# Sandwich transformer layer on eight cores: row sums in the other bank, block products spread over the tiles, first value chunk as plain products, value product one tile behind

**Profile.** How to read it: one execution, slowest core, us unless ns; L and a number is a source line. 1 busy time by engine, 2 the same in 40 slices (tenths; PEclk the granted TensorE clock), 3 DMA queues, 4 the chain that set the end, 5 groups by cost and what they waited for, 6 DMA issues and landing times.

```text
span 3050.6 us, 45928 instructions; the slowest of 8 cores (3026.7 to 3050.6 us)
## 1 busy us (share of the span) xinstructions
PE 2793.5 (92%) x15040; PEld 1436.6 (47%) x15040; DVE 1689.5 (55%) x2464; ACT 1112.7 (36%) x1669; POOL 44.1 (1%) x85
## 2 busy tenths in 40 slices
PE   2989999999999999999768799999999998999996
PEld 1467477487734443443224344444444443344442
DVE  5455555554356656655455756576676665434343
ACT  2222232232267777777662423333333331000003
POOL 0000000000000000000000000000000000000000
PEclk9999999999999999999989899999999999999998
DMA  7695696655522332331533554464464575754457
GB/s 195 169 205 139 160 231 187 183 164 132 139 66 53 83 91 46 90 91 55 106 79 125 144 106 87 86 139 86 86 141 85 107 156 90 183 111 92 81 135 244
DMA packets 69474, 377.45 MB, mean 124 GB/s; under 512 B 8704, under 2 KB 8704, under 8 KB 43520
## 3 DMA queue, kind: packets, MB, share of 16 engines
q0 software_dynamic: 12176, 152.05, 28.5%
q1 hardware_dynamic: 57072, 222.47, 23.4%
HBM read 435.25 MB, written 81.85 MB: 170 GB/s over the span
## 4 chain that ended last, share of the span: by engine, by line
PE 77%; DMA 9%; DVE 7%; issue 4%; ACT 3%; DVEq 0%; ACTq 0%; SPq 0%; POOL 0%; POOLq 0%
PE ps L769 25%; PE ps L580 18%; PE ps L834 12%; PE ps L718 6%; PE ps L640 6%; PE ps L683 5%; PE ps L730 2%; ACT P L946 2%; DMA hre<-hd 1%; DMA xe<-x_all 1%; DMA raw<-wkb 1%; DMA wv_bf<-raw 1%; DMA raw<-wvb 1%; PE ps L779 1%; DMA wk_bf<-raw 1%
## 5 line engine op out<-in xcount | busy, mean ns | idle before, releaser
L946 ACT ACTIVATE P<-ps 128x1024 bf16<-128x1024 f32 x512 | 522.6, 1026 | 195.4 <-PE ps L640 164.2
L718 PE MATMUL ps<-P,VB 128*128 128x512 bf16 x1024 | 308.8, 383 | 60.3 <-ACT P L946 48.0
L769 PE MATMUL ps<-YB,uraw 128*128 128x512 bf16 x1536 | 342.6, 379 | 0.0
L1241 DVE TENSOR_TENSOR R<-P,P 128x1024 bf16<-128x1024 bf16 x256 | 176.5, 690 | 262.3 <-ACT P L946 258.7
L907 ACT COPY sc<-ps 128x256 f32<-128x256 f32 (+1 forms) x270 | 117.2, 434 | 535.1 <-PE ps L580 530.1
L1011 ACT COPY us<-ps 128x512 f32<-128x512 f32 x192 | 112.5, 586 | 448.8 <-PE ps L769 448.8
L1351 DVE TENSOR_TENSOR us<-ps,us 128x512 f32<-128x512 f32 x192 | 130.9, 689 | 210.7 <-ACT us L1011 112.6
L769 PEld LDWEIGHTS ps<-YB,uraw 128*128 128x128 bf16 x1536 | 150.5, 98 | 181.4 <-issue 0.8
L640 PE MATMUL ps<-QT,km 128*128 128x512 bf16 x768 | 234.0, 387 | 1.2 <-DVE K L1163 1.2
L769 PE MATMUL ps<-YT,uS 128*128 128x512 bf16 x1024 | 231.5, 379 | 1.6 <-DVE YT L1128 1.6
L834 PE MATMUL ps<-comb,hre 128*128 128x512 bf16 x896 | 214.8, 388 | 15.0 <-DMA hre<-hd 12.1
(11 more groups left out here) (150 smaller groups left out, 3808.2 us busy)
## 6 DMA issues: line engine op xcount, KB each, us to landing
uraw<-w POOLq DMA_DIRECT2D x32, 2048.0 KB, 15.8
draw<-w2b POOLq DMA_DIRECT2D x16, 2048.0 KB, 15.6
xf<-x_all SPq DMA_DIRECT2D x28, 1024.0 KB, 15.6
raw<-wvb POOLq DMA_DIRECT2D x8, 2048.0 KB, 18.7
vd<-stg SPq DMA_DIRECT2D x16, 1024.0 KB, 7.6
raw<-wk_bf SPq DMA_DIRECT2D x8, 2048.0 KB, 13.2
raw<-wv_bf SPq DMA_DIRECT2D x8, 2048.0 KB, 13.6
VB<-vd SPq DMA_DIRECT2D x16, 1024.0 KB, 10.7
```

Of the source, the lines that this page charges most:

```text
L718: last = e.matmul(bank(4 + hh), VB[h % 2][:, t * 128:(t + 1) * 128], P[m % 4][:, hh * 512:(hh + 1) * 512], start=(t == 0), stop=(t == TAU ...
L769: last = e.matmul(bank(b), left, token_part(p, YB, YT, kj, 0, 512), start=(p in ("P1", "P2", "P7") and kj == 0), stop=(kj == 7), skip_grou ...
L946: e.activation(P[m % 4][:, :], ps[m % 2][:, :], AF.Exp, bias=EXP_SHIFT, scale=EXP_SCALE).then_inc(s_exp, 1)
L1241: e.tensor_tensor(dst[:, :], P[m % 4][:, :], P[(m + 1) % 4][:, :], ALU.add).then_inc(s_pair, 1)
```

**Timings so far.**

| | before |
|---|---|
| time, median of 3 runs | 3052.6 us (3052.36 to 3053.15) |
| the profiled execution's own time | 3052.48 us |
| its span (slowest of 8 cores; the others 3026.7 and up) | 3050.6 us |
| TensorE matmul busy | 2793.5 us, 92% |
| VectorE busy | 1689.5 us, 55% |
| ScalarE busy | 1112.7 us, 36% |
| granted TensorE clock, mean of each core | 0.976 to 0.980 |

**Reference program.**

```python
def layer(x):
    x = x + layernorm(attention(layernorm(x)))
    return x + layernorm(ffn(layernorm(x)))

def attention(h):                    # the four ring steps see the same k and v
    q, k, v = h @ wq.T + bq, h @ wk.T + bk, h @ wv.T + bv    # split in 16 heads
    return softmax(q @ k.T / sqrt(128)) @ v @ wo.T + bo      # row by row, per head

def ffn(h):                          # hidden size 8192
    hidden = silu(h @ W1.T) * (h @ W3.T)
    return fwht(hidden) @ W2.T       # normalised Walsh-Hadamard transform
```

**Patch.**

- The value products of chunk 0 for the core's own rows leave the list of chunks. They are made as 16 plain products for each tile of 128 rows, right behind the transposes of the next tile, in banks 0 to 3. Their weights are loaded first, into `raw[1]`; the first key chunk's load waits for the sixth x buffer, the second one's for the last plain product. VectorE takes the statistics of tile m + 1 ahead of normalising tile m.
- The block products are spread over all 32 tiles of a head (`WEAVE`): P7 is cut in two around P5, and P4 is one matmul in each of eight tiles.
- The row sums go to bank 7, at tile 10 of the next head in place of tile 29, the reciprocal and the normalising follow in the same head.
- `values` of a tile is issued one tile later. The copies of the output half and of the last block product move to match.
- Wo is turned to bf16 in DRAM in 16 pieces during heads 1 to 8, and then loaded in 16 pieces during heads 14 and 15. The last head's row sums come between the second and third column group of the output projection.

```diff
-CHUNKS = ([(n, kind, i) for n in range(3) for kind in "kv" for i in range(4)]
+CHUNKS = ([(n, kind, i) for n in range(3) for kind in "kv" for i in range(4) if (n, kind, i) != (0, "v", 0)]
...
-    ORDER = ("P1", "P2", "P6", "P7", "P5", "P3", "P4")
+    WEAVE = ([("P1", (2 * k, 2 * k + 1)) for k in range(4)] + [("P2", (2 * k, 2 * k + 1)) for k in range(4)]
+             + [("P6", (2 * k, 2 * k + 1)) for k in range(4)] + [("P7", (0, 1)), ("P7", (2, 3))]
+             + [("P5", (2 * k, 2 * k + 1)) for k in range(4)] + [("P7", (4, 5)), ("P7", (6, 7))]
+             + [("P3", (2 * k, 2 * k + 1)) for k in range(4)] + [("P4", (k,)) for k in range(8)])
...
 # gpsimd
+                e.dma_start(out=raw[1][:, :], in_=wvb[0]).then_inc(s_rawv, 16)
                 for c, (n, kind, i) in enumerate(CHUNKS):
+                    if c == 0:
+                        e.wait_ge(s_x[5], 16)
+                    if c == 1:
+                        e.wait_ge(s_vp, 8)
...
+                    if b < 10:
+                        for z in range(4):
+                            e.wait_ge(s_sc, TAU * (b - 1) + 16 * z)
+                            e.dma_start(out=wo_bf[b // 2 - 1, :, z * 2048:(z + 1) * 2048],
+                                        in_=wob[b // 2 - 1, :, z * 2048:(z + 1) * 2048]).then_inc(s_wc, 16)
...
                 for c in range(4):
-                    e.dma_start(out=Wo[:, c * 8192:(c + 1) * 8192], in_=wob[c]).then_inc(s_wo[c], 16)
+                    for z in range(4):
+                        e.wait_ge(s_sc, TAU * 14 + 4 * (4 * c + z))
+                        e.dma_start(out=Wo[:, c * 8192 + z * 2048:c * 8192 + (z + 1) * 2048],
+                                    in_=wo_bf[c, :, z * 2048:(z + 1) * 2048]).then_inc(s_wo[c], 16)
...
 # tensor
+                def plain_values(m):
+                    e.wait_ge(s_tev, 4 * (m + 1))
+                    if m >= 4:
+                        e.wait_ge(s_vpe, m - 3)
+                    w = raw[1].ap().rearrange("p (f j n) -> p j f n", f=2, j=16)
+                    for j in range(16):
+                        last = e.matmul(bank(m % 4).rearrange("p (f n) -> p f n", f=2),
+                                        XB[0][:, j * SP + m * 128:j * SP + (m + 1) * 128], w[:, j], start=(j == 0), stop=(j == 15))
+                    last.then_inc(s_vp, 1)
+
                 for m in range(8):
                     x_transposes(m)
+                    if m == 1:
+                        e.wait_ge(s_rawv, 16)
+                    if m >= 1:
+                        plain_values(m - 1)
+                plain_values(7)
...
-                            if b > 1:
-                                e.wait_ge(s_rc, b - 1)
...
                         elif p == "P7":
                             e.wait_ge(s_bS, 4 * b + 3)
                             e.wait_ge(s_be, 3 * b + 1)
+                            if b > 0:
+                                e.wait_ge(s_rc, b)
...
                 def row_sums(h):
                     e.wait_ge(s_tree, 14 * (h + 1))
-                    e.wait_ge(s_bc, 4 * min(h + 2, NB))
+                    if h + 1 < NB:
+                        e.wait_ge(s_be, 3 * (h + 1) + 1)
+                    else:
+                        e.wait_ge(s_be, 3 * NB)
...
-                            last = e.matmul(bank(6)[:, s:s + 1], src[:, s, :], sb_ones[:, 0:1],
+                            last = e.matmul(bank(7)[:, s:s + 1], src[:, s, :], sb_ones[:, 0:1],
...
+                scores(0)
+                for m in range(NH * TAU):
+                    h, t = divmod(m, TAU)
+                    if m + 1 < NH * TAU:
+                        scores(m + 1)
+                    if h < NB:
+                        woven(h, t)
+                    if t == 10 and h >= 1:
+                        row_sums(h - 1)
+                    if m >= 1:
+                        values(m - 1)
+                values(NH * TAU - 1)
...
                         for c in range(4):
-                            e.wait_ge(s_wo[c], 16)
+                            if c == 2:
+                                row_sums(NH - 1)
+                            e.wait_ge(s_wo[c], 16 * 4)
                             output_part(0, c, range(NH - 1))
...
 # scalar
-                    if t == 0 and h >= 1:
+                    if t == 1 and h >= 1:
                         e.wait_ge(s_pv, TAU * h)
...
-                    if h < NB and t in (5, 13, 21):
-                        j, p = {5: (0, 1), 13: (1, 3), 21: (2, 5)}[t]
+                    if h < NB and t in (5, 13, 19):
+                        j, p = {5: (0, 1), 13: (1, 3), 19: (2, 4)}[t]
...
-                    if h < NB and t == 28:
+                    if h < NB and t == 25:
...
 # vector
+                x_stats(0)
                 for m in range(8):
-                    x_stats(m)
+                    if m < 7:
+                        x_stats(m + 1)
                     x_norm(m)
...
-                        if i == 0 and h >= 1:
-                            out_half(h - 1)
...
                             fold(ra, rb)
+                            if i == 15:
+                                out_half(h)
                             fold(f, ra)
...
-                        if i == 4 and h < NB:
+                        if i == 3 and h < NB:
                             block_total(h, 0)
-                        if i == 5 and h >= 2:
-                            normalise(h - 2)
+                        if i == 4 and h >= 1:
+                            recip(h - 1)
...
-                        if i == 15 and h >= 1:
-                            recip(h - 1)
+                        if i == 13 and h >= 1:
+                            normalise(h - 1)
```

More of the change, by code:

```diff
@@ L86, in build_program @@
     wv_bf = nc.dram_tensor("wv_bf", [4, 128, 8192], BF16).ap()
+    wo_bf = nc.dram_tensor("wo_bf", [4, 128, 8192], BF16).ap()
     kd = nc.dram_tensor("kd", [NH, 128, 3072], BF16).ap()
@@ L247, in build_program @@
         s_xn = sem("s_xn")
+        s_rawv = sem("s_rawv")
+        s_vp = sem("s_vp")
+        s_vpe = sem("s_vpe")
+        s_stv = sem("s_stv")
         s_tp = sem("s_tp")
@@ L275, in build_program @@
         s_nrm = sem("s_nrm")
+        s_wc = sem("s_wc")
         s_wo = [sem(f"s_wo{i}") for i in range(4)]
@@ L382, in _ @@
                     e.dma_start(out=qraw[1][:, :], in_=wqb[b // 2 + 1]).then_inc(s_rq, 16)
+                    if b < 10:
[3 more added lines that the diff above has]
+                                        in_=wob[b // 2 - 1, :, z * 2048:(z + 1) * 2048]).then_inc(s_wc, 16)
+                e.wait_ge(s_wc, 16 * 16)
                 e.wait_ge(s_pj, 7 * NB)
@@ L420, in _ @@
                     load_x(m)
+                e.wait_ge(s_vpe, 8)
+                e.dma_start(out=vd[0:4, :, 0:SP].rearrange("h p k -> p h k"),
+                            in_=stg[1].ap().rearrange("p (h k) -> p h k", h=4)).then_inc(s_stv, 16)
                 norms = {1: [0], 2: [1], 3: [2], 4: [3, 4], 5: [5, 6], 6: [7]}
@@ L463, in _ @@
                 store_done(e, NC - 2)
+                e.wait_ge(s_stv, 16)
                 for h in range(2):
@@ L589, in _ @@
                             e.wait_ge(s_cp, CP * (d - 1) + 7 + w)
+                        else:
+                            e.wait_ge(s_vpe, 5 + 2 * w)
                         product("P1", w, 2 * w)
@@ L593, in _ @@
                             e.wait_ge(s_ev, EV * (d - 1) + 5 + w)
+                        else:
+                            e.wait_ge(s_vpe, 6 + 2 * w)
                         product("P2", w, 2 * w + 1)
@@ L644, in woven @@
                 def woven(b, t):
[L646 to L651, removed]
+                    p, steps = WEAVE[t]
+                    if steps[0] == 0:
                         if p == "P1":
@@ L681, in woven @@
                     dst = bank(7 if p in ("P2", "P7", "P4") else 6)
-                    for kj in (2 * part, 2 * part + 1):
+                    for kj in steps:
                         last = e.matmul(dst, weight_part(p, rw, sw, kj, 128, 0), token_part(p, XB[1], T, kj, 0, 512),
                                         start=(p in ("P1", "P2", "P7") and kj == 0), stop=(kj == 7),
-                                            skip_group_check=p in JOINS)
-                    if part == 3:
+                                        skip_group_check=p in JOINS)
+                    if steps[-1] == 7:
                         last.then_inc(s_pj, 1)
@@ L697, in row_sums, with values @@
                         for s in range(8):
-                            last = e.matmul(bank(6)[:, s:s + 1], src[:, s, :], sb_ones[:, 0:1],
+                            last = e.matmul(bank(7)[:, s:s + 1], src[:, s, :], sb_ones[:, 0:1],
                                             start=(f == 0 and s == 0), stop=(f == 1 and s == 7))
                     last.then_inc(s_rs, 1)
-                scores(0)
-                for m in range(NH * TAU):
+                def values(m):
```

(31 more changed lines are left out.)

**After the run.** Faster: a run takes 4.1% less time than it did.

| | before | after |
|---|---|---|
| time, median of 4 runs | 3052.9 us | 2927.0 us (2923.6 to 2931.4) |
| ratio | | 0.9587, 95% interval 0.9570 to 0.9603 |
| the profiled execution's own time | 3052.5 us | 2925.9 us |
| spans of the cores | 3026.7 to 3050.6 us | 2907.5 to 2924.4 us |
| TensorE matmul busy, share of the span | 2793.5 us, 92% | 2749.4 us, 94% |

A forecast was written before the change was run, and what follows sets the result against it. TensorE was taken to bound the kernel where the change acts, except at the x arrival and the end of attention. Start 28, woven heads 39 and last two heads 53 us make 120: 3052.6 to 2933 us, between 2912 and 2965.

The forecast's parts named there:

- The start, 28 us: Start of the kernel: one value chunk's two block passes leave the chain of waits, its plain products fill TensorE's waits; 28 us saved.
- the later load of the second key weights: Start: the weight load of the second key chunk moves behind the plain products and may cost some us.
- The woven heads, 39 us: Attention, 14 heads with block products: 42.2 us a head instead of 45, 39 us saved in all.
- border wait: At a woven head's border: VectorE copies the output half only after three adds, charged 1.3 us.
- That the row sums' place made the wait of 2.2 us: Each head's start: the 2.2 us wait for the reciprocal goes, as bank 6 no longer holds the sums.
- That the four tiles without a block matmul count: Woven heads: the four tiles without a block step go, as part of the fall from 45 to 42.2 us a head.
- The last two heads, 53 us: End of attention: values one tile behind and Wo already bf16 in small pieces bring 124 us to 71, 53 us less.
- That the new Wo copies stretch the reciprocal's trip: Way to slower: trip of about 41 us stalls each of eight heads 19 us, 152 in all, ending near 3085 us; slower 0.03.

**Why the prediction was right, and where it was off.**

I had forecast 120 us less, 2933 us; it is 126 us less, 2927 us. The main cause of the measured gain is attention, 100 of the 124 us by which the mean core is shorter, and in it three waits of TensorE: for the reciprocal of the row sums at each head's start, for exponentials where a tile has few or no block matmuls, and for a reciprocal on its way through DRAM beside the Wo load. Taking one remedy away at a time made attention longer by 47.5 us (row sums back in bank 6 at tile 29), 41.0 us (the value product in its own tile) and 23.4 us (Wo loaded at once from float32). The waits also cost clock: behind them TensorE ran at its lower level for a while, and some 22 us of attention's gain, counted on one core, are matmuls that run at full clock again. The other cause is the start, 28.4 us when it alone was put back. The forecast came this near in part by luck: attention gave 100 us where I had counted 92, and the stages behind it, which I had counted at nothing, came out 6 us longer.

- **The start, 28 us.** Near, but not by the sum that I gave. Two block passes leave the chain of waits, and scores began 29.5 us sooner (mean of the cores). But of the 28.1 us of the two passes 1.8 are transposes that stay, as I had said myself, so the passes give 26 and not 28. What I gave no number makes up for it. The plain products keep TensorE busy up to the first key chunk, which therefore starts at full clock and takes 24.3 us in place of 26.3. The wait for the fourth key chunk's weights fell from 4.9 to 2.3 us in the mean, but that looks like chance: it is 0 to 9 us from core to core before and 0 to 7 after. Against this, the later load of the second key weights, which I had feared, does cost something: from the start of the second key chunk to that of the third it took 24.2 us on every core before and 26.0 in the mean after, and 24.2 again when the start alone was put back. The plain products themselves, 128 large matmuls, lay in TensorE's idle time: the first key chunk began at 74.3 us against 73.7 in the mean.
- **The woven heads, 39 us.** This is the term that was mis-sized: on core 0 the first fourteen heads, which hold the block products, went from 639.2 to 588.5 us, 50.7 us less. I had taken one head's 44.96 us for all. Five of them take 46.5 to 46.7 us, about 8 us in all: after the stall at the head's border TensorE runs some matmul pairs in 1.06 us in place of 0.59, at the 1.2 GHz level and not at 2.4 (the granted clock reads 0.57 from 1035 to 1039 us, in the rows below). And a changed head takes 41.87 us where I had forecast 42.2, 4.6 us over the fourteen; its border wait is 0.8 us where I had charged 1.3. This is the half-clock stretch of the kernel before at a head's border, from the timeline of TensorE on core 0:

```profile
1033.92 0.59 PE L683 MATMUL ps<-XB,qraw 128*128 128x512 bf16 x2 [2.23 <-DVE sb_rc L1228]
1034.69 0.59 PE L718 MATMUL ps<-P,VB 128*128 128x512 bf16 x2 [0.18 <-issue]
1035.12 0.90 PE L640 MATMUL ps<-QT,km 128*128 128x512 bf16 x2
1035.81 1.06 PE L683 MATMUL ps<-XB,qraw 128*128 128x512 bf16 x2
1036.66 1.06 PE L718 MATMUL ps<-P,VB 128*128 128x512 bf16 x2
```

- **That the row sums' place made the wait of 2.2 us.** Shown: with the sums back in bank 6 at tile 29 the wait returned, 2.7 us in twelve heads, and attention grew by 47.5 us. In the program the next block product may not write bank 6 before the reciprocal has read it, and the reciprocal stood behind the head's last adds on VectorE. That the bank by itself is the cause is argued from this guard; no run has the sums in bank 6 at tile 10. The Trainium skill says, in "PSUM — Partial Sum Buffer", section "PSUM bank collisions raise a hardware error", that two engines are to be kept apart by bank and group of partitions and not by address; by that rule eight columns of sums block the whole bank. The trace shows what such a guard can cost, 2.2 us a head; a collision itself is shown by no run here.
- **That the four tiles without a block matmul count.** Off: with values one tile behind, taking block matmuls out of these tiles again cost 2.8 us in all. Before the change four such tiles took 4.8 us, as the value product had to wait for its own tile's exponential; with values one tile behind they take 3.9 us, the exponentials' own time.
- **The last two heads, 53 us.** Right in the difference: 119.4 to 67.5 us on core 0, 51.9 less. Both ends were 4 us or so too high, 124 and 71; the first because their start was reckoned with 44.96 us a head, so that part of the woven heads' time was counted here. About 25 us are the Wo load (with the old load alone put back these heads took 92.7 us), about 15 the value product one tile late (82.2 us without it), and about 13 the row sums' place (80.8 us with it as before).
- **That the new Wo copies stretch the reciprocal's trip.** The way to slower that I named did not happen. The woven heads, eight of which hold copies of Wo to bf16 through DRAM, take 41.9 to 42.2 us each from the second on, and the reciprocal's store took at most 3.7 us beside the copies. The old load does stretch it: with it put back the trip took 42 us and the stall was 24 us. The Trainium skill says in "DMA: Bandwidth & Descriptors", section "Queues, rings and completion order", that a DMA engine takes whole packets in turn from the queues that it has work for. The trace agrees in so far as the 4 KB were not passed ahead of the load: the store took 23.7 us beside it, 1.4 us in the median of that kernel. Whether waiting for turns makes up the 23.7 us is shown by no run here.
- **What I left out.** The output projection is 3.0 us longer, mean of the cores. TensorE now waits 4.2 to 4.9 us in it for the last head; before, it waited 6.5 us for head 14 ahead of the stage, and that counted as attention. The last head's row sums moved in here too. The stages behind it read 2.9 us longer, but nothing ties this to the change: with the row sums' move alone on the kernel before they took 1299.1 us, as long as in the changed kernel, and 1293.8 with the old Wo load put back.

The parts do not add up. Taken away singly from the changed kernel, the four parts of attention are worth 47.5 + 41.0 + 23.4 + 2.8 = 114.7 us, while all of them together are worth 100.1. The move of the row sums alone, on the kernel before, gave 35.4 us of attention in place of 47.5. At a head's border two waits lie over each other, the one for the reciprocal (2.2 us) and the one for the output half (1.7 us when values are in their own tile); whoever takes only one away pays for the other.

**What to carry to other kernels.**

Where two waits end at nearly the same moment, price a remedy by what the second wait leaves, and expect the parts to be worth other amounts alone than together. A tile loop whose last step depends on the slow engine of the same tile pays that engine's latency wherever the tile has no other work to fill the time. Issuing that step one tile later takes the latency away (41 us here) and makes it nearly indifferent where the other work stands (2.8 us). Look at what a small round trip through DRAM shares its time with: beside four Wo loads at once, 4 KB out and 512 KB back took 42 us and TensorE stood for 24; with Wo as bf16 in sixteen paced pieces the stall was gone. And when a stall is priced, read several of its kind, as the clock behind it may differ: 8 us of the woven heads lay in five heads that were not like the one I had read.

**What the runs showed of the hardware that I had not expected.**

A stall of only 2.2 us at a head's border was followed, in five of fourteen heads, by a stretch at the lower clock level that made the head 1.5 us longer. With the sums back in bank 6 and a stall of 2.7 us the woven heads' granted clock read 0.99 as well; with borders of 1.9 us (values in their own tile) and of 0.8 us (the changed kernel) it read 1.00. And 128 plain matmuls of 512 columns, 28 us of TensorE, could be placed in a stretch bound by VectorE and ScalarE without moving its end by more than 0.6 us, and the chunk behind them ran 2.0 us shorter, as the array was at full clock when it began.
